# A dense product of two plain fp32 passes becomes three passes of high and low parts

**Profiler page.** How to read it: one execution, slowest core, us unless ns; L and a number is a source line. 1 busy time by engine, 2 the same in 40 slices (tenths; PEclk the granted TensorE clock), 3 DMA queues, 4 the chain that set the end, 5 groups by cost and what they waited for, 6 DMA issues and landing times.

```text
span 163.5 us, 2311 instructions
## 1 busy us (share of the span) xinstructions
PE 145.6 (89%) x841; PEld 114.1 (70%) x841; DVE 90.8 (56%) x242; ACT 62.3 (38%) x119; POOL 30.4 (19%) x58
## 2 busy tenths in 40 slices
PE   0049999899999999999999899879989999999990
PEld 0037877678787788888886546654868889888880
DVE  0786799999999931490636485782477140200310
ACT  2467531111130311534737832983588262000011
POOL 4795000000000400003003265685000000000000
PEclk9999999999999999999999999999999999999999
DMA  4999999999983000000222041203000000000033
GB/s 117 319 422 427 419 407 409 418 423 413 425 306 129 0 0 4 0 2 0 64 67 65 14 116 46 69 0 72 31 0 0 4 0 0 0 0 0 4 134 134
DMA packets 7489, 22.32 MB, mean 137 GB/s; under 512 B 1051, under 2 KB 3772, under 8 KB 5426
## 3 DMA queue, kind: packets, MB, share of 16 engines
q0 software_dynamic: 3040, 17.94, 29.2%
q1 hardware_dynamic: 3856, 4.05, 8.5%
q10 hardware_dynamic: 578, 0.13, 0.5%
HBM read 20.16 MB, written 2.10 MB: 136 GB/s over the span
## 4 chain that ended last, share of the span: by engine, by line
PE 83%; DMA 5%; ACT 4%; DVE 3%; issue 2%; POOL 0%; POOLq 0%; DVEq 0%; ACTq 0%
PE psB L960 10%; PE psB L961 10%; PE psA L991 9%; PE psA L992 9%; PE psB L1239 9%; PE psB L1240 9%; DMA at_r<-adjT 5%; PE psB L1228 3%; PE psA L1228 3%; PE psA L1073 2%; PE psB L1190 2%; PE psB L970 2%; PE psB L979 2%; PE psB L1049 2%; PE psA L1204 1%
## 5 line engine op out<-in xcount | busy, mean ns | idle before, releaser
L960 PE MATMUL psB<-at_r,hi 128*128 128x512 f32 x64 | 28.4, 443 | 10.4 <-DMA at_r<-adjT 10.4
L509 DVE SCALAR_TENSOR_TENSOR odd<-at_r 128x2048 bf16<-128x2048 f32 x16 | 36.6, 2289 | 1.3
L961 PE MATMUL psB<-at_r,lo 128*128 128x512 f32 x64 | 26.5, 414 | 0.0
L991 PE MATMUL psA<-at_r,hi 128*128 128x512 f32 x64 | 26.3, 411 | 0.0
L1239 PE MATMUL psB<-at_r,y_hi 128*128 128x512 f32 x64 | 25.2, 394 | 0.0
L992 PE MATMUL psA<-at_r,lo 128*128 128x512 f32 x64 | 25.1, 392 | 0.0
L1240 PE MATMUL psB<-at_r,y_lo 128*128 128x512 f32 x64 | 25.0, 390 | 0.0
L960 PEld LDWEIGHTS psB<-at_r,hi 128*128 128x128 f32 x64 | 13.1, 204 | 13.8 <-DMA at_r<-adjT 10.7
L961 PEld LDWEIGHTS psB<-at_r,lo 128*128 128x128 f32 x64 | 13.0, 204 | 3.3 <-issue 0.7
L991 PEld LDWEIGHTS psA<-at_r,hi 128*128 128x128 f32 x64 | 12.0, 188 | 3.3 <-DVE lo L499 0.9
L707 DVE SCALAR_TENSOR_TENSOR z_sb<-ub_sb,s_col,z_sb 128x512 f32<-128x512 f32 x12 | 9.0, 754 | 8.8 <-ACT z_sb L909 8.7
(11 more groups left out here) (204 smaller groups left out, 219.3 us busy)
## 6 DMA issues: line engine op xcount, KB each, us to landing
at_r<-adjT POOLq DMA_DIRECT2D x16, 1024.0 KB, 21.7
x_sb<-x SPq DMA_DIRECT2D x4, 256.0 KB, 4.7
outT<-rt_sb SPq DMA_DIRECT2D x4, 256.0 KB, 2.7
rows<-xw_all SPq DMA_DIRECT2D x3, 256.0 KB, 2.3
rt_sb<-xT SPq DMA_DIRECT2D x1, 512.0 KB, 3.8
rows<-xw_all SPq DMA_DIRECT2D x2, 128.0 KB, 1.8
pattern_r<-pattern POOLq DMA_DIRECT2D x1, 256.0 KB, 2.9
plan_sb<-plan SPq DMA_DIRECT2D x1, 246.5 KB, 9.6
```

Source lines behind the costliest of these rows:

```text
L509: dve.scalar_tensor_tensor(odd, tile, 0.5, tile, ALU.is_gt, ALU.not_equal, accum_out=b.odd_sb[:, u:u + 1]).then_inc(s_odd, 1)
L960: pe.matmul(bank(4 + c % 2), hi0[:, t, :], rhs, start=(t == 0), stop=False)
L961: mm = pe.matmul(bank(4 + c % 2), lo0[:, t, :], rhs, start=False, stop=(t == T - 1))
L991: pe.matmul(bank(c), hi1[:, t, :], rhs, start=(t == 0), stop=False)
```

**Timings so far.**

- time, median of 3 runs: 165.55 us (165.45 to 165.7)
- the profiled execution: 165.31 us, span 163.5 us
- TensorE busy: 145.6 us (89%), weight loads 114.1 us (70%)
- VectorE busy: 90.8 us (56%)
- ScalarE busy: 62.3 us (38%)
- GpSimd busy: 30.4 us (19%)
- granted TensorE clock, mean: 0.999
- the plain dense passes, with both layers' products: 4 copies of 128x512 by ScalarE, 598 ns each; 16 tests by VectorE, 2289 ns each

**Computes.**

```python
h = relu(layernorm(x))
neigh1 = adj @ h
x1 = swish(neigh1 @ W + b)
neigh2 = adj @ x1
x2 = swish(neigh2 @ W + b)
x = x + x2
h = relu(layernorm(x))
XW = h @ W1
Z = leaky_relu((XW @ a_row)[:, None] + (XW @ a_col)[None, :], 0.01)
den = exp(Z)
num = adj @ den
att = where(num != 0, den / num, 0)
out = x + adj @ (att @ XW)
```

**Patch.** The high part of a chunk's sum is rounded to fp32r by ScalarE where the copy was, the low part is subtracted by VectorE, `W` is split once by VectorE, and `first_dense` multiplies high by high, low weight by high, and high weight by low. `first_dense` and the reuse of the PSUM banks wait for the low part. On VectorE the four new subtractions stand after tests 0, 5 and 10 and after the third `second_low`. On TensorE `first_dense(1)` comes after `first(8)`.

```diff
-    t_sb = b.slot("t_sb", [F, CH], 8, part=0)
+    t_hi = b.slot("t_hi", [F, CH], 8, part=0, dtype=FP32R)
+    t_lo = b.slot("t_lo", [F, CH], 7, part=2, dtype=FP32R)
+    w_hi = b.at("w_hi", [F, F], b.at_off + (T + 7) * 4 * N + 12 * CH, FP32R)
+    w_lo = b.at("w_lo", [F, F], b.at_off + (T + 7) * 4 * N + 12 * CH + 4 * F, FP32R)
...
+            def first_product_low(c):
+                dve.wait_ge(s_t1, c + 1)
+                if c > 0:
+                    dve.wait_ge(s_d1, c)
+                dve.tensor_tensor(t_lo, bank(4 + c % 2), t_hi.bitcast(FP32), ALU.subtract).then_inc(s_tl, 1)
...
-            for u in range(4):
+            dve.wait_ge(s_ld, 5 * 16)
+            chain.step(dve.tensor_copy(w_hi, b.w0_sb))
+            chain.mark(dve.tensor_tensor(w_lo, b.w0_sb, w_hi.bitcast(FP32), ALU.subtract))
+            test(0)
+            first_product_low(0)
+            for u in range(1, 4):
                 test(u)
             second_low(0)
-            for u in range(4, 9):
+            test(4)
+            test(5)
+            first_product_low(1)
+            for u in range(6, 9):
                 test(u)
             second_low(1)
-            for u in range(9, 14):
+            test(9)
+            test(10)
+            first_product_low(2)
+            for u in range(11, 14):
                 test(u)
             second_low(2)
+            first_product_low(3)
             for u in range(14, 16):
                 test(u)
             second_low(3)
...
-                act.activation(t_sb, bank(4 + c % 2), ACT.Copy).then_inc(s_t1, 1)
+                act.activation(t_hi, bank(4 + c % 2), ACT.Copy).then_inc(s_t1, 1)
...
                 if a == 0 and c >= 2:
-                    pe.wait_ge(s_t1, c - 1)
+                    pe.wait_ge(s_tl, c - 1)
...
             def first_dense(c):
                 pe.wait_ge(s_ld, 5 * 16)
-                pe.wait_ge(s_t1, c + 1)
+                pe.wait_ge(s_tl, c + 1)
                 if c > 0:
                     pe.wait_ge(s_act1, c)
-                pe.matmul(bank(6), b.w0_sb, t_sb, start=True, stop=True).then_inc(s_d1, 1)
+                pe.matmul(bank(6), w_hi, t_hi, start=True, stop=False)
+                pe.matmul(bank(6), w_lo, t_hi, start=False, stop=False)
+                pe.matmul(bank(6), w_hi, t_lo, start=False, stop=True).then_inc(s_d1, 1)
...
-                pe.wait_ge(s_t1, C)
+                pe.wait_ge(s_tl, C)
...
             first(7)
+            first(8)
             first_dense(1)
-            first(8)
+            first(9)
             second_dense(1)
-            first(9)
             first(10)
```

More of the change, by code:

```diff
@@ L248, in build_fast @@
     s_p1 = sem("s_first_product_done")
-    s_t1 = sem("s_first_product_copied")
+    s_t1 = sem("s_first_product_high")
+    s_tl = sem("s_first_product_low")
     s_d1 = sem("s_first_dense_done")
```

**Outcome.** Change in run time: +2.7%.

The changed kernel takes 170.14 us (median of 4, 169.35 to 170.47) against 165.61 us before in the same comparison: 1.027 times as long, 95% interval 1.023 to 1.031, or 4.5 us more. The profiled execution took 170.47 us, with a span of 168.6 us. The executions differ in TensorE's mean granted clock: three of the four have 0.988 or 0.989 (169.88 to 170.47 us) and one has 0.998 (169.35 us).

A forecast was written before the change was run, and what follows sets the result against it. It took TensorE's chain, waiting for subtractions in VectorE's order, as the bound: third product about 4.35 us later, 0.17 us given back, so 165.55 + 4.15 = 169.7 us, between 168.7 and 171.3 us; chance of slower 0.95.

The forecast's parts named there:

- VectorE's chain: VectorE's program order: tests 2.40 us apart, low parts between them, test 1 starting at about 22.3 us and not 20.46 us.
- the third low part's end: VectorE behind test 10: ten tests (24.05 us), three low parts (1.3 us), 0.1 us wait, own 0.69 us; near 48.2 us.
- TensorE's wait: Before the third dense product: TensorE there near 45 us, idle some 3.3 us until the third low part.
- the second layer's first unit: On TensorE: its low part comes 1.85 us later, so it starts near 30.1 us and not 28.22 us.
- The saving on the products: TensorE's dense products: two plain passes (0.86 us) become three at 0.23 us (0.69 us), 0.17 us for each of four chunks.
- Its sum of 4.15 us: Whole kernel: third product ends about 4.35 us later, last product gives back 0.17 us; some 4.15 us reach the end.
- slower passes after the long stall: TensorE behind its long idle time: reason given for the range's high side, 171.3 us; no term in the sum.
- the refill of the pipe: TensorE after 3.3 us idle: with this refill the third product ends about 4.35 us later; no size of its own.
- the best case: Strongest way to the other side: VectorE's low parts come early enough, 164.1 us; chance of faster 0.03.
- both savings: On TensorE: 0.17 us for each of four chunks plus the hidden 0.73 us copy wait, 1.4 us at best.
- the unit moved ahead of the second dense product: TensorE's order: this unit can hide the 0.73 us in which TensorE waited for the copy.

**Why the prediction was right, and what it left out.**

The main cause of the measured 4.5 us is the place of the new subtraction in VectorE's order. The third chunk's dense product (`first_dense`) waits for its low part, the new subtraction, which stands behind VectorE's tests 9 and 10, of 2.40 us each. The high part was ready at 43.27 us, the low part at 47.97 us, and TensorE stood idle for 3.15 us; behind that wait its passes ran at half the clock, which cost another 1.66 us. With nothing changed but the places of VectorE's tests among its subtractions, the kernel took 164.48 us in place of 170.14 us, less than the 165.5 us of the kernel before, with all three passes and all the added work in it. Moving the one subtraction ahead of one test gave 167.63 us and left no half clock in the trace.

- **VectorE's chain.** The prediction added up test by test when VectorE would come to each subtraction. It put the third low part's end near 48.2 us (measured 47.97 us), TensorE's wait at 3.3 us (3.15 us), and the second layer's first unit near 30.1 us (29.85 us). This was right and carried the sum: a queue of instructions of 2.40 us each on an engine that hardly waits can be timed from the profile before. The terms that it lists for the low part's end add up to 48.4 us and not to 48.2 us; from the start of the last test to the subtraction it is 2.22 us (45.06 to 47.28 us) and not 2.40 us, which makes up for it.
- **The saving on the products.** It said that two plain passes, 0.86 us together, become three of 0.23 us each, and that 0.17 us are saved for a product. The three passes start 0.23 us apart in the trace, and the stages of the second and fourth chunk's product became 0.26 and 0.18 us shorter. With both engines in the better order the kernel took 164.48 us with three passes and 165.15 us with the plain ones; the intervals of the two ratios overlap a little, so the saving rests on the starts in the traces. The Trainium skill, page "FP8 and Floating Point Precision", section "TensorE Precision Notes", has a true fp32 product as four passes through the array; in time the trace nearly agrees, with 0.86 us for a plain product beside 0.23 us for an fp32r pass, 3.7 times as long.
- **What it left out: the clock behind the wait.** Its sum of 4.15 us had no term for TensorE's clock and only widened the range for "slower passes after the long stall". The passes behind the 3.15 us of idle time started 0.43 us apart in place of 0.23 us, at a granted clock of 0.50 (1.2 GHz), which cost 1.66 us in the trace (4.18 us for the third product and a unit, 2.52 us for the fourth). With 13 dummy passes put into that wait, the two executions at full clock took 168.28 and 168.39 us, against 169.88 to 170.47 us for the three of the changed kernel with a mean clock of 0.988 or 0.989. The changed kernel's own execution at 0.998 took 169.35 us, only 0.5 to 1.1 us less than those three; it was not traced, and where it lost the rest stays open. The page "TensorE: Matmul & The Clock Gate" of the Trainium skill, section "What's actually happening", says that the clock has two states, of 1.2 and 2.4 GHz, and is set by how busy the engine has recently been; the trace agrees here, with 0.50 behind the idle time and 1.00 before it. That the sum came out only 0.4 us under the measured 4.5 us is partly luck, as its other terms were too large: in the profiled executions, whose last dense stage starts 5.2 us apart, the half clock makes 1.66 us and all else 3.5 us, not 4.15 us. VectorE's third low part came 0.2 us earlier than it said, a wait of 0.17 us that the kernel before had ahead of the second layer's third unit went away, and the refill of the pipe, which has no size of its own in the prediction (its sums leave some 0.36 us for it), measures 0.08 us at the first pass (0.31 us to the next start, not 0.23 us).
- **What it had wrong: the best case.** It held that both savings might stand if VectorE came in time, for 164.1 us, and counted 0.73 us for the unit moved ahead of the second dense product. With VectorE's order changed the kernel took 164.48 us, near that. But in the kernel before, the move alone gave nothing, 165.56 us against 165.48 us: the wait for the copy went, and a wait of 0.94 us for VectorE's third `second_low`, behind 14 tests, took its place. With VectorE's order changed as well, and the plain passes kept, the gain was 0.44 us (165.15 us against 165.59 us, ratio 0.9953 to 0.9999) and not 0.73 us. The loads come next: TensorE then waits 0.4 us for unit 9 of the matrix, and 0.5 us with the three passes.

**What to carry to other kernels.**

When an operand takes a detour over another engine, the cost is not the 0.69 us of the added instruction but what stands ahead of it in that engine's order; add up that engine's queue to the point of the wait, and move work that nobody waits for (here the tests) behind what somebody waits for. A saving on one engine is worth nothing while the next thing that it needs is pinned by another engine's queue, so follow the saved time to the next wait before it is counted. And a wait of TensorE can cost more than its length, as the passes behind it may run at half the clock.

**What was not expected of the hardware.**

- TensorE's clock fell to half after waits of 3.15 us and, in one profiled execution, 2.02 us. It did not fall in the traces after waits of 1.34 us (the new subtraction one test earlier), 1.06 us (the changed kernel) and 0.94 us (the kernel before with TensorE's order changed). Both times the half clock lasted for some 3.4 us.
- By the mean clocks, whether it falls differs between executions of one kernel: the one with dummy passes took 168.28 to 171.56 us, at mean granted clocks of 1.000 to 0.990, and the changed kernel 169.35 us at 0.998 and 169.88 to 170.47 us at 0.988 or 0.989.
- The first passes of every trace start 0.43 us apart while the windows give a granted clock of 1.00 there (the kernel before from 10.44 to 16.15 us). How long this lasts differs between executions. In the three traces that share the changed kernel's order up to there, it ended at 14.3 us (the changed kernel), 15.4 us (the subtraction one test earlier) and 16.8 us (dummy passes), and the wait before the second layer's first unit was 1.06, 1.34 and 2.02 us long. The pace of the starts shows what the column does not.
